# Projecting with high and low weights side by side: 512 moving columns per loaded block

## The diff under test

For each block of weights the high and the low half now lie beside each other in one tile `wp`, 256 columns each. The block of high activations is loaded once and multiplied with all 512 columns in one matmul, which fills a whole bank: columns 0 to 255 hold high by high, columns 256 to 511 high by low. Low activations by high weights are added to the second half. At the end of a tile VectorE adds the second half to the kept rows, and then the first half to that. The hidden layer is as it was.

```diff
+        def weight_piece(par, k):
+            if k < PIECES // 2:
+                c = slice(k * PIECE, (k + 1) * PIECE)
+                return wraw[:, c], wh[par][:, c], wl[par][:, c]
+            n = k - PIECES // 2
+            raw = wraw[:, k * PIECE:(k + 1) * PIECE].rearrange("p (n d) -> p n d", d=D)
+            c = slice(n * HCP, (n + 1) * HCP)
+            return raw, wp[par][:, c, 0, :], wp[par][:, c, 1, :]
...
-                                w = slice(KC * HD + c * D, KC * HD + (c + 1) * D)
                                 for h in range(2):
                                     tok = slice(h * P, (h + 1) * P)
-                                    last = three_pass(bank67[:, h, 0:D], (hid_h[:, c, tok], hid_l[:, c, tok]),
-                                                      (wh[par][:, w], wl[par][:, w]), c == 0, c == HC - 1)
+                                    pe.matmul(bank67[:, h, :], hid_h[:, c, tok],
+                                              wp[par][:, c, :, :].rearrange("p o d -> p (o d)"),
+                                              start=(c == 0), stop=False)
+                                    last = pe.matmul(bank67[:, h, D:2 * D], hid_l[:, c, tok], wp[par][:, c, 0, :],
+                                                     start=False, stop=(c == HC - 1))
...
-                dve.tensor_tensor(result, bank67[:, :, 0:D],
+                dve.tensor_tensor(result, bank67[:, :, D:2 * D],
                                   kept[:, bass.ds(t % 2, 1), :, :].rearrange("p o h d -> p (o h) d"),
-                                  ALU.add).then_inc(s_res, 1)
+                                  ALU.add).then_inc(s_sum, 1)
+                dve.wait_ge(s_sum, t + 1)
+                dve.tensor_tensor(result, bank67[:, :, 0:D], result, ALU.add).then_inc(s_res, 1)
```

More of the change, by code:

```diff
@@ L70, in ssm_moe_kernel @@
         wraw = sb("wraw", [P, WC])
-        wh0 = sb("wh0", [P, WC], F32R)
-        wl0 = sb("wl0", [P, WC], F32R)
+        wh0 = sb("wh0", [P, KC * HD], F32R)
+        wl0 = sb("wl0", [P, KC * HD], F32R)
+        wp0 = sb("wp0", [P, HC, 2, D], F32R)
         ident = sb("ident", [P, P])
@@ L168, in ssm_moe_kernel @@
         hid_l = sb("hid_l", [P, HC, TT], F32R)
-        wh1 = sb("wh1", [P, WC], F32R)
-        wl1 = sb("wl1", [P, WC], F32R)
-        wh, wl = [wh0, wh1], [wl0, wl1]
+        wh1 = sb("wh1", [P, KC * HD], F32R)
+        wl1 = sb("wl1", [P, KC * HD], F32R)
+        wp1 = sb("wp1", [P, HC, 2, D], F32R)
+        wh, wl, wp = [wh0, wh1], [wl0, wl1], [wp0, wp1]
         token_r = token[:].rearrange("p i b -> p (i b)")
-        lo_hot = wh1[:, 0:NR * P].rearrange("p (r c) -> p r c", r=NR)
+        lo_hot = wp1[:, :, :, :].rearrange("p n o d -> p (n o d)").rearrange("p (r c) -> p r c", r=NR)
         slot_r = wl1[:, 0:NR * NSLOT].rearrange("p (r s) -> p r s", r=NR)
@@ L257, in ssm_moe_kernel @@
         s_res = sem("s_res")
+        s_sum = sem("s_sum")
         s_out = sem("s_out")
@@ L286, in ssm_moe_kernel @@
         PIECE = WC // PIECES
+        HCP = HC * 2 // PIECES
+        def weight_piece(par, k):
[6 more added lines that the diff above has]
+            return raw, wp[par][:, c, 0, :], wp[par][:, c, 1, :]
         def wait_apart(engine, *waits):
@@ L369, in first_weights @@
             def first_weights(k):
-                c = slice(k * PIECE, (k + 1) * PIECE)
+                raw, high, low = weight_piece(0, k)
                 pool.wait_ge(s_rawf if k < PIECES // 2 else s_rawp, 16)
-                pool.tensor_scalar(wh[0][:, c], wraw[:, c], 1.0, 0.0, ALU.mult, ALU.add).then_inc(s_wsh, 1)
+                pool.tensor_scalar(high, raw, 1.0, 0.0, ALU.mult, ALU.add).then_inc(s_wsh, 1)
                 pool.wait_ge(s_wsh, k + 1)
-                pool.tensor_tensor(wl[0][:, c], wraw[:, c], wh[0][:, c].bitcast(F32),
-                                   ALU.subtract).then_inc(s_wsl, 1)
+                pool.tensor_tensor(low, raw, high.bitcast(F32), ALU.subtract).then_inc(s_wsl, 1)
             def low_weights(par, nth, k):
-                c = slice(k * PIECE, (k + 1) * PIECE)
+                raw, high, low = weight_piece(par, k)
                 pool.wait_ge(s_wsh, nth * PIECES + (k + 1))
-                pool.tensor_tensor(wl[par][:, c], wraw[:, c], wh[par][:, c].bitcast(F32),
-                                   ALU.subtract).then_inc(s_wsl, 1)
+                pool.tensor_tensor(low, raw, high.bitcast(F32), ALU.subtract).then_inc(s_wsl, 1)
             for k in range(PIECES):
@@ L628, in high_weights @@
             def high_weights(par, nth, k):
-                c = slice(k * PIECE, (k + 1) * PIECE)
+                raw, high, _ = weight_piece(par, k)
                 if k == 0:
@@ L634, in high_weights @@
                     act.wait_ge(s_rawp, (nth + 1) * 16)
-                act.copy(wh[par][:, c], wraw[:, c]).then_inc(s_wsh, 1)
+                act.copy(high, raw).then_inc(s_wsh, 1)
             def tile(t, split=None):
```

## What the kernel has to compute

```python
# x: 2 x 2048 tokens of 256; y = layernorm(x1), x1 = x + mixer(layernorm(x))
expert_ids = argmax(softmax(y @ router_w.T))
h = square(relu(y @ expert_fc[e]))       # 256 -> 1024
out = x1 + h @ expert_proj[e].T          # 1024 -> 256, e the token's expert
```

## The kernel as it stood

| what | before |
|---|---|
| median of three runs | 444.02 us |
| profiled execution | 443.44 us, span 441.8 us |
| TensorE matmul busy | 386.7 us (88%), 2901 matmuls |
| VectorE, ScalarE, GpSimd busy | 274.7, 210.2, 235.8 us |
| granted TensorE clock, mean | 0.942 |
| granted TensorE clock in the experts' windows | 1.00 |
| chain that ended last | PE 66%, issue 11%, DVE 8%, ACT 6%, POOL 3% |

### One profiled run, no edit

How to read it: one execution, slowest core, us unless ns; L and a number is a source line. 1 busy time by engine, 2 the same in 40 slices (tenths; PEclk the granted TensorE clock), 3 DMA queues, 4 the chain that set the end, 5 groups by cost and what they waited for, 6 DMA issues and landing times.

```text
span 441.8 us, 8930 instructions
## 1 busy us (share of the span) xinstructions
PE 386.7 (88%) x2901; PEld 358.3 (81%) x2902; DVE 274.7 (62%) x550; ACT 210.2 (48%) x393; POOL 235.8 (53%) x247
## 2 busy tenths in 40 slices
PE   4699999999998317699999999999999999999980
PEld 2398999967776217699999999999999899999980
DVE  2778564327999876266766575765666666566660
ACT  3165765214332300365755747545755844664440
POOL 3274665314343217557773777853773774576331
PEclk9999999769999855899999999999999999999995
DMA  7920000000102450134241133341341153102110
GB/s 225 366 123 1 1 0 1 1 1 0 77 22 100 174 214 1 50 120 138 102 164 48 29 127 147 120 143 48 115 144 48 27 183 103 31 25 54 38 41 21
DMA packets 13727, 37.28 MB, mean 84 GB/s; under 512 B 2572, under 2 KB 8079, under 8 KB 11664
## 3 DMA queue, kind: packets, MB, share of 16 engines
q1 hardware_dynamic: 9648, 26.90, 17.0%
q0 software_dynamic: 4064, 10.20, 8.0%
HBM read 28.53 MB, written 9.60 MB: 86 GB/s over the span
## 4 chain that ended last, share of the span: by engine, by line
PE 66%; issue 11%; DVE 8%; ACT 6%; POOL 3%; DMA 2%; DVEq 1%; SPq 0%; POOLq 0%; ACTq 0%
PE bank L690 18%; PE bank L691 17%; PE bank L692 17%; PE bank L695 4%; ACT wh L635 3%; ACT gate L643 3%; DVE gate L1189 3%; PE bank L888 2%; PE bank L768 2%; POOL wh L430 2%; PE bank L734 2%; PE bank L817 2%; DMA rows<-x_in_dram 1%; DVE bank L1202 1%; DVE yg L1079 1%
## 5 line engine op out<-in xcount | busy, mean ns | idle before, releaser
L690 PE MATMUL bank<-xe_h,wl 128*128 128x256 f32 x320 | 90.6, 283 | 2.8 <-DVE xe_l L1195 1.6
L690 PE MATMUL bank<-wh,hid_l 128*128 128x256 f32 x320 | 91.5, 286 | 0.0
L691 PE MATMUL bank<-wl,hid_h 128*128 128x256 f32 x320 | 89.8, 281 | 0.0
L692 PE MATMUL bank<-xe_h,wh 128*128 128x256 f32 x320 | 89.8, 281 | 0.0
L691 PE MATMUL bank<-xe_l,wh 128*128 128x256 f32 x320 | 89.8, 281 | 0.0
L692 PE MATMUL bank<-wh,hid_h 128*128 128x256 f32 x320 | 89.8, 281 | 0.0
L643 ACT ACTIVATE gate<-bank 128x512 f32<-128x512 f32 x80 | 47.6, 595 | 76.6 <-PE bank L692 75.8
L1202 DVE SCALAR_TENSOR_TENSOR bank<-bank,gate 128x512 f32<-128x512 f32 x80 | 55.9, 698 | 43.9 <-ACT gate L643 43.6
L382 POOL TENSOR_TENSOR wl<-wraw,wh 128x1024 fp32r<-128x1024 f32 x28 | 67.3, 2426 | 0.7 <-ACT wh L635 0.6
L690 PEld LDWEIGHTS bank<-xe_h,wl 128*128 128x128 f32 x320 | 60.9, 190 | 4.1 <-issue 2.0
L691 PEld LDWEIGHTS bank<-wl,hid_h 128*128 128x128 f32 x320 | 60.8, 190 | 0.0
(11 more groups left out here) (190 smaller groups left out, 733.1 us busy)
## 6 DMA issues: line engine op xcount, KB each, us to landing
wraw<-fc_dram SPq DMA_DIRECT2D x8, 1024.0 KB, 4.9
wraw<-proj_dram SPq DMA_DIRECT2D x8, 1024.0 KB, 5.0
x_rows<-rows SPq DMA_DIRECT2D x4, 1064.0 KB, 4.1
rows<-x_in_dram SPq DMA_DIRECT2D x8, 512.0 KB, 7.3
fetched<-x_rows,id_in POOLq DMA_INDIRECT x44
out_dram<-gate,id_out POOLq DMA_INDIRECT x40
place_s<-place_dram SPq DMA_DIRECT2D x1, 264.0 KB, 6.3
w_gate_s<-w_gate_dram SPq DMA_DIRECT2D x1, 256.0 KB, 6.1
```

Source lines behind the costliest of these rows:

```text
L690: pe.matmul(dst, lhs[1], rhs[0], start=start, stop=False)
L691: pe.matmul(dst, lhs[0], rhs[1], start=False, stop=False)
L692: return pe.matmul(dst, lhs[0], rhs[0], start=False, stop=stop)
```

## Timing with the edit

The kernel now needs 0.86% more time.

The kernel got slower: 447.37 us against 444.33 us (medians of 13 runs each, taken side by side), ratio 1.0086 with a 95% interval of 1.006 to 1.0112, that is 2.7 to 5.0 us more. (The ratio is estimated from the single runs; it is not the quotient of the two medians.)

A forecast was written before the change was run, and what follows sets the result against it. The prediction took TensorE to set the pace in the experts, its project matmuls following without a gap. Saving 2.6 us, less 0.75 and 0.3, gave about 1.6 us less: 442.4 us, 8 times in 10 between 440.6 and 444.6.

The forecast's parts named there:

- the 1.03 us that VectorE waits anyway: VectorE's wait for the next tile's first Relu; inside the run the second addition, 0.69 us, was to fit in it.
- the six waits of the transposes for VectorE: Six tiles where transposes wait for VectorE: what projecting saves ahead of them is lost, 6 times 8 times 7 ns, 0.3 us.
- The gain of the projection: Project part of each tile: 16 matmuls fewer in 20 tiles, 6 to 13 ns each, saves 1.9 to 4.2 us.
- most tiles at the shorter pitch: Project matmuls: most tiles run at 0.113 us per 256 columns, not 0.120, so the saving is nearer its low end.
- strongest way to the slower side: Project part: a 512-column matmul takes twice 0.113 to 0.120 us, nothing saved, 444.8 us; slower overall got 0.16.
- The bare last addition: Last tile, before the store: the second addition lies uncovered and costs about 0.75 us.

## Afterwards

### Why the prediction was wrong

**What was forecast and what came.** The forecast was 442.4 us, 1.6 less than before, with 440.6 to 444.6 as range; the kernel took 447.37 us, 3 us more than the kernel before beside it (0.6 to 1.1% by the interval).

**The main cause: a collision of VectorE with GpSimd, made longer by some 0.9 us.** The second addition at a tile's end lets GpSimd's store, and behind it the splitting of the next expert's weights into high and low halves, start later: in one tile 0.95 us against TensorE's work, 0.73 of it by the addition and the rest because TensorE starts the next expert sooner. In 6 tiles, the first of experts 1 to 6, the splitting then covers more of VectorE's layernorm of the next tile, which cannot finish until GpSimd's operation has: it took 2.4 us instead of 1.5 in one such tile, and TensorE's transposes waited 10.1 us in all instead of 4.9. Delaying GpSimd alone in the kernel before, by one addition of 0.67 us, took 447.7 us against 444.25, and the second addition alone, with the old projection, took 449.66 (the traces put 4.7 us of the rise down to it). With the operation it collides with left out, the changed kernel fell to 436.85 us and the kernel before to 438.25.

The delay of the splitting against the layernorm is the same story in every kernel: in all six first tiles of the five kernels that collide, the layernorm ends 0.46 to 0.49 us after the two splitting operations. One such tile of each, in us:

| kernel, one first tile | splitting | layernorm starts, takes | ends after the splitting |
|---|---|---|---|
| before | 311.24 to 316.04 | 315.04, 1.48 | 0.48 |
| after | 314.43 to 319.20 | 317.31, 2.37 | 0.48 |
| new projection, one addition | 310.84 to 315.65 | 314.47, 1.65 | 0.47 |
| old projection, two additions | 317.53 to 322.31 | 320.56, 2.21 | 0.46 |
| before, a GpSimd addition of 0.67 us ahead of the splitting | 313.65 to 318.45 | 316.90, 2.02 | 0.47 |
| after, second operation left out | 308.63 to 311.06 | 311.52, 0.73 | - |

**The step that failed.** The forecast said that inside the run the second addition fits in the 1.03 us that VectorE waits anyway, and counted only 0.75 us at the last tile. For VectorE that was right: after the additions at a change of expert it still idled 0.64 us. For GpSimd, which waits for that addition, it was not looked at: the delay of the store and of the splitting was put at nothing without a reason. Together with TensorE's sooner start it cost 5.2 us of waits at the transposes; the new projection with one addition had only 1.4 us more of them than before. The forecast also took the six waits of the transposes for VectorE as a place where a saving is lost. They were a collision already under way: the layernorm took 1.48 us before, twice its 0.73 elsewhere, and its length depended on when GpSimd had started.

**The gain of the projection: right in size, in good part by luck.** The forecast was 1.9 to 4.2 us from 320 matmuls fewer, 6 to 13 ns each, 2.6 us as the likely value. With the collision out of both kernels the 19 distances from one tile's last addition to the next tile's add up to 227.25 us before and 224.76 after, 2.5 us less. But 1.06 us of it is not the price of matmuls: it lies between an expert's last matmul and the next expert's first, which follows sooner, for example 0.38 us after the last one's start instead of 0.59. Why it does was not tried. The other 1.4 us are 4.5 ns per matmul, below the forecast. In the tiles of even experts that are not first, 256 columns followed at 0.114 to 0.118 us, and 512 plus 256 columns take 0.35 us, as much as three of them: such tiles stayed at 11.55 us. In odd experts the old pitch was 0.120 us, and the tiles fell from 11.94 to 11.84. In an expert's first tile it was 12.31 to 12.07. The forecast had most tiles at the shorter pitch; 11 of the 20 belong to odd experts, at the longer one.

**The rate per column.** The forecast's strongest way to the slower side was that a 512-column matmul takes twice a 256-column one, 444.8 us. It holds in even experts (0.23 to 0.24 us against 0.114 to 0.118) but explains nothing of the loss: the new projection with one addition took 442.96 us.

**The bare last addition: right.** Last matmul to store went from 2.26 to 2.99 us, 0.73 us.

**The sum, as measured.** 5.2 us more waits at the transposes, 2.5 us less from the projection, 0.7 us more at the end: 3.4 us, against 3.0 by the medians and 2.7 to 5.0 by the interval.

### What to carry to other kernels

An operation that fits in its own engine's idle time can still cost: follow who waits for it, and ask what that engine starts next and what this will then run beside. An operation that takes twice its usual time in some places is a sign of a collision whose length depends on when the other engine started; here a shift of 0.6 to 0.95 us cost about 0.6 us in each of six tiles, whether the change, a bare second addition or an idle addition on GpSimd made it. Moving the victim earlier can be worse, as the 470.74 us with the earlier layernorm show, where TensorE's longer waits also cost it clock: take the two apart for the whole period, not in one tile. No run here does that with all the work kept.

### What was not expected of the hardware

At a granted clock of 1.00 the same fp32r matmul of 256 columns follows the one before at 0.114 us (in some stretches 0.118) in the hidden parts of even experts' tiles and at 0.120 us in the mean in those of odd experts, whose weights lie in the second pair of buffers, before and after the change alike. Whether it is the place of the buffers was not tried.

Leaving out one GpSimd operation of 2.4 us in each change of expert made the kernel before 5.9 us faster by the medians (438.25 against 444.12 us); in the traces the distances between its tiles fell by 5.3 us, all of it in the six first tiles (13.20 to 12.31 us). So the collision was costing the tuned kernel about 1.2% all the while, though the page shows GpSimd busy for only 53% of the span.
